# Order of the first loads, stores and stack copies in a fused decoder layer

### Which function is being tuned?

```python
x = layernorm(x + attention(x))            # 16 heads of 32, 4 key/value heads, rotary, full softmax, then Wo
x = layernorm(x + mlstm(x, ctx, ctx))      # q = x, k = v = ctx, 16 heads, causal decay from two gates
x = layernorm(x + moe(x))                  # 16 experts of 256, best 2 of each token, plus one shared expert of 512

# attention, per sequence
scores = einsum('bshd,bthd->bhst', q, k) * scale
out = einsum('bhst,bthd->bshd', softmax(scores), v) @ Wo
```

### Which lines change?

On SyncE, `late` is no longer sent ahead of the turns. In the first turn `wo_sb` follows the copies into `q_stack` and counts on `first_in`; the other six follow the two rows of maxima. On GpSimd, the first turn sends the copies into `k_stack` first, then loads `x_sb` and `ctxT_sb`, then merges the gate weights and splits the context; the four clearing stores are sent after the first turn's body. TensorE waits for the six late loads ahead of the gates' matmuls, and for `wo_sb` ahead of L1386.

```diff
@@ -252,7 +252,7 @@
         ranks_of_turn = ps[:, 0, 0:2 * ST * E]
 
 
-        first_in, late_in = sig("first_in", 11 * 16), sig("late_in", 7 * 16)
+        first_in, late_in = sig("first_in", 11 * 16), sig("late_in", 6 * 16)
         wqkv_in = [sig(f"wqkv_in{c}", 16) for c in range(KC)]
         consts = sig("consts", 1)
         fills = sig("fills", 1)
@@ -362,7 +362,7 @@
                      (mask_sb[:, :], mask), (gw_raw, gate_w), (iota_sb[:, :], iota), (before_sb[:, :], before),
                      (gb_sb[0:H, :], gate_b[0]), (gb_sb[H:GR, :], gate_b[0]),
                      (gb_sb[GR:GR + H, :], gate_b[1]), (gb_sb[GR + H:2 * GR, :], gate_b[1])]
-            late = [(wo_sb[:, :, :], wo), (rw_sb[:, :, :], router_w), (rb_sb[:, :], router_b.partition_broadcast(P)),
+            late = [(rw_sb[:, :, :], router_w), (rb_sb[:, :], router_b.partition_broadcast(P)),
                     (lns_sb[:, :], ln_scale.partition_broadcast(P)),
                     (su_sb[:, :, :], su), (sg_sb[:, :, :], sg), (sd_sb[:, :, :], sd)]
             sp.dma_start(xT_sb[:, :, :], xT[0]).then_inc(xT_in.sem, 16)
@@ -371,10 +371,6 @@
             sp.wait_ge(consts.sem, 1)
             for dst, src in first:
                 sp.dma_start(dst, src).then_inc(first_in.sem, 16)
-            sp.wait_ge(first_in.sem, 11 * 16)
-            for dst, src in late:
-                sp.dma_start(dst, src).then_inc(late_in.sem, 16)
-
 
             def body(b, y, w, more):
                 if y is not None:
@@ -392,11 +388,17 @@
                     stack(sp, q_stack, qkT_hi, qkT_lo, None, q_in, ("hi", "hi", None))
                     wait(sp, qk_lo_done, b, 2)
                     stack(sp, q_stack, qkT_hi, qkT_lo, None, q_in, (None, None, "lo"))
+                    if y is None:
+                        sp.wait_ge(first_in.sem, 11 * 16)
+                        sp.dma_start(wo_sb[:, :, :], wo).then_inc(first_in.sem, 16)
 
                     wait(sp, m_hi_done, b, 1)
                     sp.dma_start(q_stack[96:97, :, :].bitcast(F32), m_hi[:, :].bitcast(F32)).then_inc(m_in.sem, 16)
                     wait(sp, m_lo_done, b, 1)
                     sp.dma_start(q_stack[97:98, :, :].bitcast(F32), m_lo[:, :].bitcast(F32)).then_inc(m_in.sem, 16)
+                    if y is None:
+                        for dst, src in late:
+                            sp.dma_start(dst, src).then_inc(late_in.sem, 16)
 
                     if y is not None:
                         wait(sp, qk2_ready, y, H)
@@ -422,26 +424,30 @@
                 nc.gpsimd.iota(no_pairs[:, j, :, 0], [[1, P]], base=N + P * j, channel_multiplier=0).then_inc(fills.sem, 1)
             for r in range(GQ):
                 nc.gpsimd.memset(one_col[:, r, r:r + 1], 1.0).then_inc(pro.sem, 1)
-            pool.wait_ge(wqkv_in[KC - 1].sem, 16)
-            pool.dma_start(x_sb[:, :, :], x_v[0]).then_inc(x_in.sem, 16)
-            pool.dma_start(ctxT_sb[:, :, :], ctxT[0]).then_inc(ctxT_in.sem, 16)
-            pool.wait_ge(fills.sem, 4 + E * N // P // P)
-            pool.dma_start(ids_dram[0:E * N, :].rearrange("(p n) o -> p (n o)", p=P),
-                           no_pairs.rearrange("p j r two -> p (j r two)")).then_inc(ids_clear.sem, 16)
-            pool.dma_start(ids_dram[E * N:E * N + SPARE, :].rearrange("(o r) two -> o (r two)", o=1),
-                           no_pairs[0:1, :, :, :].rearrange("p j r two -> p (j r two)")).then_inc(ids_clear.sem, 16)
-            pool.dma_start(x2_dram[N:N + SPARE, :].rearrange("(j p) d -> p j d", p=P),
-                           no_rows.unsqueeze(1).to_broadcast([P, SPARE // P, D])).then_inc(ids_clear.sem, 16)
-            pool.dma_start(sum_dram[N:N + SPARE, :].rearrange("(j p) d -> p j d", p=P),
-                           no_rows.unsqueeze(1).to_broadcast([P, SPARE // P, D])).then_inc(ids_clear.sem, 16)
             pool.wait_ge(pro.sem, 2 + GQ)
 
-            pool.wait_ge(first_in.sem, 11 * 16)
-            for g in range(2):
-                for lo in (GR * g, GR * g + H):
-                    nc.gpsimd.tensor_copy(gw_f[:, 0:KC, lo:lo + H], gw_raw[:, 0:KC, g, :]).then_inc(gsum.sem, 1)
-                    nc.gpsimd.tensor_tensor(gw_f[:, KC:2 * KC, lo:lo + H], gw_raw[:, KC:2 * KC, g, :],
-                                            gw_raw[:, 2 * KC:3 * KC, g, :], ALU.add).then_inc(gsum.sem, 1)
+            def load_context():
+                pool.dma_start(x_sb[:, :, :], x_v[0]).then_inc(x_in.sem, 16)
+                pool.dma_start(ctxT_sb[:, :, :], ctxT[0]).then_inc(ctxT_in.sem, 16)
+
+            def clear_rows():
+                pool.wait_ge(fills.sem, 4 + E * N // P // P)
+                pool.dma_start(ids_dram[0:E * N, :].rearrange("(p n) o -> p (n o)", p=P),
+                               no_pairs.rearrange("p j r two -> p (j r two)")).then_inc(ids_clear.sem, 16)
+                pool.dma_start(ids_dram[E * N:E * N + SPARE, :].rearrange("(o r) two -> o (r two)", o=1),
+                               no_pairs[0:1, :, :, :].rearrange("p j r two -> p (j r two)")).then_inc(ids_clear.sem, 16)
+                pool.dma_start(x2_dram[N:N + SPARE, :].rearrange("(j p) d -> p j d", p=P),
+                               no_rows.unsqueeze(1).to_broadcast([P, SPARE // P, D])).then_inc(ids_clear.sem, 16)
+                pool.dma_start(sum_dram[N:N + SPARE, :].rearrange("(j p) d -> p j d", p=P),
+                               no_rows.unsqueeze(1).to_broadcast([P, SPARE // P, D])).then_inc(ids_clear.sem, 16)
+
+            def merge_gates():
+                pool.wait_ge(first_in.sem, 11 * 16)
+                for g in range(2):
+                    for lo in (GR * g, GR * g + H):
+                        nc.gpsimd.tensor_copy(gw_f[:, 0:KC, lo:lo + H], gw_raw[:, 0:KC, g, :]).then_inc(gsum.sem, 1)
+                        nc.gpsimd.tensor_tensor(gw_f[:, KC:2 * KC, lo:lo + H], gw_raw[:, KC:2 * KC, g, :],
+                                                gw_raw[:, 2 * KC:3 * KC, g, :], ALU.add).then_inc(gsum.sem, 1)
 
             def centre(y):
                 step = Steps(pool, center_step, y)
@@ -464,7 +470,16 @@
                     if b is not None:
                         wait(pool, rope_done, b, 1, rest=rest)
                     centre(y)
+                def send_keys():
+                    wait(pool, t_ready, b, 0)
+                    wait(pool, qk_lo_done, b, 2, rest=rest)
+                    stack(pool, k_stack, qkT_hi, qkT_lo, KC, k_in, K_ROWS)
+
                 if b is not None:
+                    if y is None:
+                        send_keys()
+                        load_context()
+                        merge_gates()
 
                     wait(pool, ctxT_in, b, 16)
                     if y is not None:
@@ -477,10 +492,8 @@
                     if more:
                         wait(pool, ctx_lo_done, b, 1, rest=rest)
                         pool.dma_start(ctxT_sb[:, :, :], one(ctxT, b + 1)).then_inc(ctxT_in.sem, 16)
-
-                    wait(pool, t_ready, b, 0)
-                    wait(pool, qk_lo_done, b, 2, rest=rest)
-                    stack(pool, k_stack, qkT_hi, qkT_lo, KC, k_in, K_ROWS)
+                    if y is not None:
+                        send_keys()
 
                 if w is not None:
                     wait(pool, pairs_done, w, 1, rest=rest)
@@ -521,6 +534,7 @@
                         pool.dma_start(x_sb[:, :, :], one(x_v, b + 1)).then_inc(x_in.sem, 16)
 
             body(0, None, None, True)
+            clear_rows()
             body(1, 0, None, True)
             pool.wait_ge(ids_clear.sem, 4 * 16)
             with pool.Fori(2, B - 1) as i:
@@ -1104,6 +1118,7 @@
                     wait(pe, ctx_lo_done, y, 1)
                     if w is None:
                         pe.wait_ge(gwlo.sem, 12)
+                        pe.wait_ge(late_in.sem, 6 * 16)
                     n = 0
                     for side, (hi, lo) in enumerate(((x1T_hi, x1T_lo), (ctxT_hi, ctxT_lo))):
                         for c in range(KC):
@@ -1380,7 +1395,7 @@
                 if b is not None:
                     wait(pe, att_done, b, KC)
                     if y is None:
-                        pe.wait_ge(late_in.sem, 7 * 16)
+                        pe.wait_ge(first_in.sem, 12 * 16)
                     for t in range(ST):
                         for c in range(KC):
                             ins = nc.tensor.matmul(ps[:, 6 + t, :], attT[:, c, P * t:P * t + P], wo_sb[:, c, :],
```

### What did one profiled run look like?

How to read it: one execution, slowest core, us unless ns; L and a number is a source line. 1 busy time by engine, 2 the same in 40 slices (tenths; PEclk the granted TensorE clock), 3 DMA queues, 4 the chain that set the end, 5 groups by cost and what they waited for, 6 DMA issues and landing times.

```text
span 2018.8 us, 35358 instructions
## 1 busy us (share of the span) xinstructions
PE 1835.8 (91%) x10992; PEld 1176.2 (58%) x10993; DVE 1143.9 (57%) x2407; ACT 644.5 (32%) x1355; POOL 691.1 (34%) x752
## 2 busy tenths in 40 slices
PE   3879999999999999999999999998789999999990
PEld 1556675766657576675766657576455444454440
DVE  1467766767677677767767676676432222222225
ACT  0142433335233352433435243342312212221224
POOL 4034232342423324232342423322224444444440
PEclk7789999999999999999999999998899999999995
DMA  8154342444424344242444424333415576656549
GB/s 283 43 119 113 59 122 73 93 113 92 122 63 102 89 100 121 62 122 73 92 114 92 122 56 109 82 85 73 147 43 129 111 187 171 126 120 145 93 74 342
DMA packets 151421, 225.94 MB, mean 112 GB/s; under 512 B 31889, under 2 KB 106641, under 8 KB 148817
## 3 DMA queue, kind: packets, MB, share of 16 engines
q1 hardware_dynamic: 102048, 132.94, 25.0%
q0 software_dynamic: 38112, 91.86, 19.9%
q10 hardware_dynamic: 11216, 0.61, 0.4%
HBM read 94.44 MB, written 48.57 MB: 71 GB/s over the span
## 4 chain that ended last, share of the span: by engine, by line
PE 77%; DVE 11%; issue 4%; ACT 3%; DMA 2%; SPq 1%; POOL 1%; DVEq 0%; ACTq 0%; POOLq 0%
PE ps L1606 14%; PE ps L1159 11%; PE ps L1097 8%; PE ps L1625 7%; PE ps L1386 6%; PE ps L1361 5%; PE ps L1245 4%; PE ps L1281 3%; PE ps L1350 3%; DVE arden L898 3%; PE ps L1228 3%; DVE smax L880 3%; PE ps L1111 2%; PE ps L1207 2%; PE ps L1594 2%
## 5 line engine op out<-in xcount | busy, mean ns | idle before, releaser
L1606 PE MATMUL ps<-ug_w,rowsT 128*128 x632 | 289.5, 601 | 8.0 <-SPq L1455 4.6
L489 POOL DMA_INDIRECT routed_ids<-pair_w,pos_w x64 | 64.1, 1001 | 453.8 <-DVE pair_w L776 409.4
L1606 PEld LDWEIGHTS ps<-ug_w,rowsT 128*128 128x128 f32 x632 | 121.5, 193 | 162.0 <-issue 162.0
L1495 POOL DMA_INDIRECT sum_rows<-y_sb,pairs x79 | 125.8, 1592 | 247.4 <-DVE y_sb L1573 125.1
L880 DVE TENSOR_REDUCE smax<-ps 128x2 f32<-128x512 f32 x256 | 163.5, 679 | 26.4 <-PE ps L1281 26.4
L1097 PE MATMUL ps<-wqkv_sb,xT_sb 128*128 128x256 f32 (+1 forms) x512 | 172.2, 489 | 6.0 <-DMA wqkv_sb<-in_wqkv 6.0
L898 DVE RECIPROCAL arden<-ps 128x256 f32<-128x256 f32 x64 | 112.5, 1758 | 114.2 <-PE ps L1350 104.6
L1561 DVE SCALAR_TENSOR_TENSOR silu<-tanh,ps 128x256 f32<-128x256 f32 x79 | 33.3, 421 | 249.8 <-ACT tanh L1516 249.8
L990 DVE SCALAR_TENSOR_TENSOR weighted<-ps,decay 128x384 f32<-128x384 f32 x256 | 140.1, 553 | 60.6 <-PE ps L1228 51.4
L633 ACT ACTIVATE decay<-ps,g_col 128x256 f32<-128x256 f32 x256 | 121.6, 475 | 137.8 <-PE ps L1209 100.6
L1281 PE MATMUL ps<-k_stack,q_stack 96*128 96x256 f32 x512 | 113.3, 326 | 41.8 <-DMA q_stack<-qkT_lo 25.8
(11 more groups left out here) (253 smaller groups left out, 3636.7 us busy)
## 6 DMA issues: line engine op xcount, KB each, us to landing
q_stack<-qkT_hi SPq DMA_DIRECT2D x128, 128.0 KB, 3.9
mk_stack<-ctxT_hi SPq DMA_DIRECT2D x128, 128.0 KB
mq_stack<-qkT_hi SPq DMA_DIRECT2D x128, 128.0 KB, 2.4
ug_w<-in_expert_ug SPq DMA_DIRECT2D x16, 1024.0 KB, 5.3
xT_sb<-in_xT SPq DMA_DIRECT2D x16, 512.0 KB, 3.2
x_sb<-in_x POOLq DMA_DIRECT2D x16, 512.0 KB, 3.8
ctxT_sb<-in_ctxT POOLq DMA_DIRECT2D x16, 512.0 KB, 3.9
ctx_sb<-in_ctx_in POOLq DMA_DIRECT2D x16, 512.0 KB, 7.7
```

What stands on the lines that cost most here:

```text
L1495: pool.indirect_dma_start(out=sum_dram, out_offset=bass.IndirectOffsetOnAxis(ap=tables.pairs[:, m, 0:1], axis=0), in_=y_sb[:, m % W, :], i ...
L1606: ins = nc.tensor.matmul(ps[:, 2 + k % 2, :], rowsT[:, k % 2, c, :], ug_w[:, bass.ds(slot, 1), c, :].rearrange("p o n -> p (o n)"), start= ...
```

### How fast was the old version?

| what | value |
|---|---|
| median of 3 runs | 2019.02 us |
| profiled execution | 2020.32 us, span 2018.8 us |
| TensorE matmuls | 1835.8 us busy, 91% of the span |
| VectorE, ScalarE, GpSimd | 1143.9, 644.5 and 691.1 us busy |
| chain that ended last | TensorE 77%, VectorE 11%, issue 4%, ScalarE 3%, DMA 2% |
| longest wait of a TensorE matmul up to 140 us | 24.2 us, L1281, ended by the DMA of `q_stack` from `qkT_lo` |

### Faster or slower?

New time over old: 0.998, so close to no change.

The changed kernel takes 2012.86 us (median of 15 runs, 2011.49 to 2016.22) against 2016.08 us for the kernel before in the runs beside it (15 runs, 2013.22 to 2022.39). The ratio over all these runs is 0.998 with a 95% interval of 0.9971 to 0.9989, so it is 4 us faster, between 2.2 and 5.8; the two medians lie 3.2 us apart. The profiled executions, 2020.32 us before and 2011.49 us after, lie further apart than the medians do, so what follows goes by points inside the traces. The first table gives one moment of the program in each row (us from the start of the span).

What follows compares the result with a forecast made beforehand. First scores were taken to wait for query copies sharing the DMA engines; 2019 - 12 (copies 9.9, VectorE some 2) + 3 (clears) = 2010 us, 8 times in 10 between 2004 and 2017 us.

Steps and rivals of the forecast that it cites:

- What bounded the first turn: First turn: scores wait for query copies sharing the DMA engines; sending rivals behind them takes 9.9 us off 23.2 us.
- the second turn's 13.3 us: Second turn: the same twelve query copies take 13.3 us, taken as what the first turn needs without its rivals.
- The 2 us of VectorE: Before the first query copies: VectorE's rotary addition, 2.44 us beside GpSimd's context split, gives some 2 us back.
- The late weights, moved, cost nothing: Late weights sent after the maxima are wanted some 30 us on, so they should cost nothing.
- The clears: 3 us predicted: Ahead of the second turn's mLSTM query-stack copies: 2.5 MB, 9.7 us of DMA time, some 5 us idle; 3 us lost.
- the case given 0.51: Whole kernel: time within 0.5% of before, chance 0.51; faster by over 0.5% had 0.43, slower 0.06.
- The way to a slower end: Second turn: clears stretch the mLSTM's and attention's query transfers 9.9 us each, giving 2027 us; slower by over 0.5%: 0.06.

### Why the prediction held in its range and missed the size of the cost

The main cause of the outcome: of 13.7 us won in the first turn, 7.5 were lost again in the second, where the four clearing stores (2.5 MB) now share the DMA engines with the copies that fill the mLSTM's query stack. With the stores alone put back ahead of the first turn, the changed kernel took 2005.53 us instead of 2012.86 (0.9936 of before instead of 0.998), and those copies, counted from the first one sent to ScalarE's next write of the query parts, took 9.6 us instead of 17.1.

**What bounded the first turn.** The prediction said that the first scores wait for query copies that share the DMA engines, and that 9.9 us come off. They came off: the copies fell from 23.2 to 11.8 us, 1.5 us more than said; the rest of the 13.7 us is that they were sent 2.3 us sooner. The 1.5 us are an error of the model: the second turn's 13.3 us, taken for it, hold a rival of their own. In the kernel before, those copies were sent from 113.06 us on, and from 113 to 115 us the DMA engines moved 0.45 MB of GpSimd's load of the contexts and 0.03 MB of SyncE's queue. In the kernel after, with that load done, the second turn's copies took some 11 us. Most of the gain was the late weights. With those alone moved and all else as before, the first scores started at 39.00 us instead of 49.00, and the kernel took 2005.48 us, less than the full change does.

**The 2 us of VectorE.** The rotary addition took 2.42 us beside GpSimd's split of the context and 0.49 us without it, as predicted. The Trainium skill, SBUF — State Buffer, "Who interferes with whom", says that a VectorE instruction with two SBUF inputs contends with a GpSimd instruction that reads SBUF, and that the one which comes second blocks. The trace agrees: GpSimd's split began at 19.88 us, the addition at 20.14, and it ended only after the split did, at 22.56, while the multiplication just before it, with one input from PSUM, kept its 0.32 us. The place of the split in the program is not what counts: with the late weights alone moved, the split stayed ahead of the turn, the context landed sooner, the split was over at 20.19 us, and the addition took 0.49 us.

**The late weights, moved, cost nothing.** That held: nothing on the chain waited for them, and the kernel with only them moved shows the second turn's copies at 9.6 us as before.

**The clears: 3 us predicted, 7.5 measured.** The prediction named the right mechanism and the right place. The failing step is its last one: "Some 5 us of it fit into idle time before those copies are due, and the rest shares the engines with them. I put 3 us on the path." It had estimated 9.7 us of DMA time, so 4.7 us were left over, and it took only part of them as lost, as if sharing made them cheaper. (The 2.5 MB are 2.62 million bytes, as the profile counts them, so 10.1 us at its 260 GB/s, and 5.1 us left over.) The copies have no such room: in the kernel before they already kept the DMA engines 0.87 busy from 105 to 110 us. Nor was there much sharing: the first of these copies was sent at 88.94 us, and from 89 to 93 us the DMA engines moved 1.61 MB of GpSimd's queue and nothing of SyncE's. What did not fit ahead of the copies was paid in full, as far as the two amounts run can tell. With 1 MB of clears left in that place the copies took 9.6 us, so nothing was paid; the other 1.5 MB bring the 7.5 us.

Of these, 2.4 us are a second effect that the prediction did not have: the copies, being late, met two loads of 0.5 MB for the following turn, which had been sent when the copies had almost landed. With those two loads sent later the copies took 14.75 us instead of 17.1, in one trace; from 100 to 102 us the kernel after moved 0.38 MB of GpSimd's load and 0.10 MB of the copies, where the kernel with the loads sent later moved 0.39 MB of the copies. The other 5.2 us for 1.5 MB make about 300 GB/s, a rate that the DMA engines showed in this stretch (290 to 363 GB/s).

The Trainium skill, DMA: Bandwidth & Descriptors, "Queues, rings and completion order", says that each DMA engine takes turns between the queues that have work. The trace differs from that where it mattered: no turns from 89 to 93 us, with three of SyncE's copies sent; only from 93 to 96 us did both queues move (0.51 MB of GpSimd's and 0.33 MB of SyncE's). Meanwhile the sending itself slowed, eight copies needing 9.29 us instead of 5.15.

**The sum.** 12 - 3 = 9 us were forecast, and 4 (2.2 to 5.8) came. The time of 2012.86 us lies within 2004 to 2017, and the change within half a per cent, the case given 0.51. Part of the closeness is luck: the forecast started from 2019.02 us, a median of three runs, and fifteen give 2016.08, from which the same sum makes 2007, 6 us too fast. And two misses partly cancel: the first turn gave 1.7 us more than forecast, the clears took 4.5 us more. In the two traces the gain is 5.65 us at the end of the delayed copies and 8.9 us in the whole span; what comes between is not explained, and the medians do not show it. With the clears ahead of the first turn again the gain was 0.9936, about 13 us, as much as the 12 us forecast for the first turn.

**The way to a slower end**, both transfers of the second turn stretched by 9.9 us each, did not occur. Only one of the two transfers was stretched: the attention's query copies of the second turn were sent in 5.11 us for eight, against 5.33 before, since the clears were done by then. With the clears alone moved behind the first turn and everything else as before, the second turn's copies took 8.1 us longer, the first turn's landed 5.9 us sooner, and the ratio was 0.9995 (0.9985 to 1.0006).

### What carries over to other kernels?

When a transfer is moved off one critical wait, look up the next wait that runs on the same DMA engines, and count the idle time ahead of it against the megabytes moved: here 1 MB sent 4.1 us ahead was free, and of 2.5 MB what did not fit was paid in full. Then look at what was sent close behind the delayed transfer, since it will now run beside it. A change of several moves should be timed one move at a time: here one of them, the late weights, held the whole gain, and another gave more than half of it back.

### What did the runs show of the hardware?

**A large transfer on GpSimd's queue held SyncE's copies back almost altogether.** In the kernel after, 1.61 MB of the clears moved from 89 to 93 us and nothing of the copies sent from 88.94 us on. The kernel before shows the same with one load of 0.5 MB: from 113 to 115 us 0.45 MB of it moved, and 0.03 MB of SyncE's queue, on which copies were sent from 113.06 us on.

**TensorE's clock differs between the traces at one place, and that is worth about as much as the change.** At the end of the first turn TensorE stands for 2.93 us, in every trace, while VectorE takes reciprocals. Behind this pause its granted clock fell in some traces and not in others. Two stretches that hold the output projection's first matmuls, in the kernel after and in the changed kernel with the clears sent first (busy time of each engine; the third number from the end is the granted clock, then DMA share and GB/s):

```profile
70.00:75.00 5.00, 3.40 (x4) 1.50 (x5) 1.51 (x2) 0.00 (x0) 0.00 (x0) 0.66 0.28 54
```

```profile
73.00:78.00 5.00, 4.32 (x10) 2.01 (x11) 1.10 (x3) 0.00 (x0) 0.00 (x0) 1.00 0.23 46
```

A mean of 0.66 is a mix of the two levels, 1.2 and 2.4 GHz, and 1.00 is 2.4 GHz throughout. The 16 matmuls of this projection, in the kernel after, with the clears first, and with 1 MB of clears behind the turn (start, duration):

```profile
71.59 8.83 PE ps L1401 x16
```

```profile
73.68 7.13 PE ps L1403 x16
```

```profile
74.72 10.18 PE ps L1406 x16
```

From the second row of the maxima sent (50.23 us after, 53.16 us with the clears first) to the first `mq_stack` copy (88.94 and 89.33 us) it takes 38.7 us in the first and 36.2 us in the second. The kernel before took 38.2 us; with its clears alone moved it took 35.6 us, and with its late weights alone moved 36.1. So single traces of kernels that differ by 2 us must be compared at points close to the change, as with the 9.6 and 17.1 us here. There is one trace of each kernel, so it is open whether the kernel or the single execution decides: the kernel with only 1 MB behind the turn sends its other clears nearly as early as the one with all of them first, and took 39.5 us from the one point to the other.
